# Magnitude totals one tile earlier, an output panel's low part ahead of them, and both layer norms on VectorE, in a decoder block on eight cores

## What was changed

The `pMean` matmuls stand between the first and the second tile of the last value product. `weight_low(O0)` stands ahead of VectorE's wait for the totals. `quantise_up` of the first FFN panel stands ahead of the third tile and its clamp behind the last norm. The norms of attention and FFN are one VectorE operation each, (x - mean) * scale, where they were a ScalarE activation with scale and bias; GpSimd makes only the scale.

```diff
--- before.py
+++ after.py
@@ -145,7 +145,7 @@
     cm_sc = small("cm_sc", [P, 2, 5])
     cm_first = small("cm_first", [P, 2, KT])
     ln_mv = small("ln_mv", [P, 2, TT, 2])
-    ln_sc = small("ln_sc", [P, 2, 4, TT])
+    ln_sc = small("ln_sc", [P, 2, 2, TT])
     nm = small("nm", [P, SLOTS // 2, 2, 4])
     sm = small("sm", [P, SLOTS, GH])
     sums = small("sums", [P, 3, 5])
@@ -659,15 +659,12 @@
             def layernorm_scales(which, groups, stat, chain):
 
                 for a, b in groups:
-                    m, var = ln_mv[:, which, a:b, 0], ln_mv[:, which, a:b, 1]
-                    s = [ln_sc[:, which, i, a:b] for i in range(4)]
+                    var = ln_mv[:, which, a:b, 1]
+                    s = [ln_sc[:, which, i, a:b] for i in range(2)]
                     pool.wait_ge(stat, 2 * b)
-                    chain.mark(g.tensor_tensor(s[2], var, eps[:, 0, a:b], ALU.add))
-                    chain.mark(g.tensor_tensor(s[3], zero[:, a:b], m, ALU.subtract))
+                    chain.mark(g.tensor_tensor(s[1], var, eps[:, 0, a:b], ALU.add))
                     chain.settle()
-                    chain.mark(g.tensor_tensor(s[0], s[2], half[:, a:b], ALU.pow))
-                    chain.settle()
-                    chain.mark(g.tensor_tensor(s[1], s[3], s[0], ALU.mult))
+                    chain.mark(g.tensor_tensor(s[0], s[1], half[:, a:b], ALU.pow))
 
             def quantised(i):
 
@@ -938,11 +935,6 @@
             s.activation(nothing[:, :], zero[:, 0:1], ACT.Exp)
 
 
-            for gi, (a, b) in enumerate(LN_GROUPS):
-                act.wait_ge(xa_scales, 4 * (gi + 1))
-                for tt in range(a, b):
-                    s.activation(xa_xl[:, tt, :], xt[:, 1 + tt, :], ACT.Identity, bias=ln_sc[:, 0, 1, tt:tt + 1],
-                                 scale=ln_sc[:, 0, 0, tt:tt + 1]).then_inc(xa_norm_done, 1)
             for k in range(KT):
                 act.wait_ge(xa_T_done, k + 1)
                 s.activation(xa_hi[:, k, :], xa_pT[k], ACT.Copy).then_inc(xa_hi_done, 1)
@@ -997,11 +989,6 @@
                     raise_late(2 * NI + LATE_STEPS.index(u))
 
 
-            def ff_normalise(tt):
-                act.wait_ge(ff_scales, 4 * (tt + 1))
-                s.activation(ff_xl[:, tt, :], xt[:, 1 + tt, :], ACT.Identity, bias=ln_sc[:, 1, 1, tt:tt + 1],
-                             scale=ln_sc[:, 1, 0, tt:tt + 1]).then_inc(ff_norm_done, 1)
-
             def ff_scale_x(tt):
                 act.wait_ge(xscale, XSC * (tt + 1))
                 s.activation(ff_xl[:, tt, :], ff_xl[:, tt, :], ACT.Identity, bias=magic[:, :],
@@ -1009,7 +996,6 @@
 
             raise_late(2 * NI + 2)
             for tt in range(TT):
-                ff_normalise(tt)
                 if tt in (1, 2):
                     ff_scale_x(tt - 1)
                 if tt == 1:
@@ -1362,13 +1348,13 @@
 
             mlink = Chain(dve, mean_link)
             weight_low(Q1)
+            weight_low(O0)
 
             dve.wait_ge(total_done, 3)
             mlink.mark(v.tensor_scalar(mean[:, :, 0], pMean[:, 0:3], 1.0 / (D * INNER), FLOOR, ALU.mult, ALU.max))
             mlink.settle()
             mlink.mark(v.tensor_scalar(mean[:, :, 2], mean[:, :, 0], 1.0 / 127.0, None, ALU.mult))
             v.reciprocal(mean[:, :, 1], mean[:, :, 0]).then_inc(mean_done, 1)
-            weight_low(O0)
 
 
             def ln_statistics(which, tiles, chain):
@@ -1396,15 +1382,21 @@
                     dve.wait_ge(late_up, i - FFQ_VECTOR + 1)
                 v.tensor_scalar(w, w, MAGIC - 1.0, MAGIC + 1.0, ALU.max, ALU.min).then_inc(clamp_done, 1)
 
+            def xa_normalise(tt):
+                dve.wait_ge(xa_scales, 2 * (tt + 1))
+                v.tensor_scalar(xa_xl[:, tt, :], xt[:, 1 + tt, :], ln_mv[:, 0, tt, 0:1], ln_sc[:, 0, 0, tt:tt + 1],
+                                ALU.subtract, ALU.mult).then_inc(xa_norm_done, 1)
+
             xa_stat = Chain(dve, xa_stats)
             cm_stat.settle()
             for tt in range(TT):
-                if tt == TT - 1:
+                if tt == TT - 2:
                     quantise_up(0)
-                    quantise_clamp(0)
                 dve.wait_ge(val_done, tt + 1)
                 dve.wait_ge(gate_done, tt + 1)
                 v.tensor_tensor(cm_acc[tt], gate[:, tt, :], cm_acc[tt], ALU.mult).then_inc(gv_done, 1)
+                if tt:
+                    xa_normalise(tt - 1)
                 dve.wait_ge(base_done, tt + 1)
                 dve.wait_ge(gv_done, tt + 1)
                 v.tensor_tensor(xt[:, 1 + tt, :], xt[:, 1 + tt, :], cm_acc[tt], ALU.add).then_inc(x1_done, 1)
@@ -1412,6 +1404,9 @@
                     if b == tt + 1:
                         dve.wait_ge(x1_done, b)
                         ln_statistics(0, range(a, b), xa_stat)
+
+            xa_normalise(TT - 1)
+            quantise_clamp(0)
             for k in range(KT):
                 dve.wait_ge(xa_hi_done, k + 1)
                 v.tensor_tensor(xa_lo[:, k, :], xa_pT[k], xa_hi[:, k, :].bitcast(F32),
@@ -1479,6 +1474,9 @@
 
             def x_scales(tt):
                 a = [xs[:, n, tt:tt + 1] for n in range(5)]
+                dve.wait_ge(ff_scales, 2 * (tt + 1))
+                v.tensor_scalar(ff_xl[:, tt, :], xt[:, 1 + tt, :], ln_mv[:, 1, tt, 0:1], ln_sc[:, 1, 0, tt:tt + 1],
+                                ALU.subtract, ALU.mult).then_inc(ff_norm_done, 1)
                 dve.wait_ge(ff_norm_done, tt + 1)
                 xchain.mark(v.tensor_reduce(a[0], ff_xl[:, tt, :], AX_X, ALU.max, apply_absolute_value=True))
                 xchain.settle()
@@ -1809,7 +1807,7 @@
                 wh, wl = w_hi[VAL[n] % RING], w_lo[VAL[n] % RING]
                 kh, kl = k_hi[n % 2], k_lo[n % 2]
                 for tt in range(TT):
-                    if n == 3 and tt == 2:
+                    if n == 3 and tt == 1:
                         pe.wait_ge(consts_done, 1)
                         pe.wait_ge(sums_done, 3)
                         for i in range(3):
```

## What the kernel has to compute

```python
def _layernorm(x, axis=-1, eps=1e-05):
    m = jnp.mean(x, axis=axis, keepdims=True)
    v = jnp.var(x, axis=axis, keepdims=True)
    return (x - m) / jnp.sqrt(v + eps)

# end of the first part (channel mix)
k2 = jnp.square(jax.nn.relu(xk @ W_key2))
r2 = jax.nn.sigmoid(xr @ W_recept2)
return x + r2 * (k2 @ W_value2)

# FFN: weights in three levels, by the mean magnitude of the whole matrix
def _weight_quant(w):
    scale = 1.0 / jnp.clip(jnp.mean(jnp.abs(w)), 1e-05)
    wq = jnp.clip(jnp.round(w * scale), -1.0, 1.0) / scale
    return w + jax.lax.stop_gradient(wq - w)
def _act_quant(x):
    scale = 127.0 / jnp.clip(jnp.max(jnp.abs(x), axis=-1, keepdims=True), 1e-05)
    xq = jnp.clip(jnp.round(x * scale), -128.0, 127.0) / scale
    return x + jax.lax.stop_gradient(xq - x)
gate = jax.nn.silu(_bitlinear(x, w_gate))
up = _bitlinear(x, w_up)
return _bitlinear(gate * up, w_down)

# the block
x = x + _L0_attn_ref(_layernorm(x, axis=-1), ...)
x = x + _L0_xattn_ref(_layernorm(x, axis=-1), ctx_768, Wq, Wk, Wv, Wo, bo)
x = x + _L0_ffn_ref(_layernorm(x, axis=-1), w_gate, w_up, w_down)
```

## Where the time went without the edit

| what | value |
|---|---|
| median of 3 timed runs | 437.12 us (435.95 to 437.5) |
| the profiled execution | 436.6 us |
| its span, slowest core (5) | 434.8 us; all cores 432.7 to 434.8 us |
| PE busy | 397.7 us (91%) |
| DVE busy | 316.6 us (73%) |
| ACT busy | 236.3 us (54%) |
| POOL busy | 128.6 us (30%) |
| PE share of the chain that ended last | 59%, DVE 20%, ACT 7%, POOL 5% |
| granted TensorE clock, core 5, 282.4 to 296 us | 0.73 |
| the same, 296 to 328 us | 0.81 |
| the same, 356 to 381 us | 1.00 |

### One profiled run, no edit

How to read it: one execution, slowest core, us unless ns; L and a number is a source line. 1 busy time by engine, 2 the same in 40 slices (tenths; PEclk the granted TensorE clock), 3 DMA queues, 4 the chain that set the end, 5 groups by cost and what they waited for, 6 DMA issues and landing times.

```text
span 434.8 us, 5152 instructions; the slowest of 8 cores (432.7 to 434.8 us)
## 1 busy us (share of the span) xinstructions
PE 397.7 (91%) x1810; PEld 296.0 (68%) x1810; DVE 316.6 (73%) x546; ACT 236.3 (54%) x436; POOL 128.6 (30%) x150
## 2 busy tenths in 40 slices
PE   0489999999999989999999999969996989999996
PEld 0367888888888458888888888837885547744542
DVE  4698999875999987978555155568757874768663
ACT  1868997746233328447431464035358993536661
POOL 3153036220122350440000000046775662523110
PEclk9989999999999999888888888878888889999999
DMA  7876009903066307453805997211945562000001
GB/s 185 266 197 200 1 19 285 308 38 96 0 151 190 96 2 207 152 149 92 281 15 148 307 269 275 74 41 54 228 108 149 140 192 100 0 2 0 26 24 48
DMA packets 27784, 55.58 MB, mean 128 GB/s; under 512 B 1264, under 2 KB 1648, under 8 KB 27760
## 3 DMA queue, kind: packets, MB, share of 16 engines
q1 hardware_dynamic: 27760, 55.27, 44.3%
HBM read 54.22 MB, written 1.05 MB: 127 GB/s over the span
## 4 chain that ended last, share of the span: by engine, by line
PE 59%; DVE 20%; ACT 7%; issue 7%; POOL 5%; DMA 1%; SPq 0%; POOLq 0%; DVEq 0%; ACTq 0%
PE ps L1824 10%; PE ps L1754 8%; PE ps L1882 6%; PE ps L1614 4%; PE ps L1619 4%; PE ps L1615 4%; PE ps L1758 4%; PE ps L1935 4%; PE ps L1799 3%; DVE tm_ab L1189 2%; PE ps L2021 2%; PE ps L1903 2%; PE ps L1924 2%; DVE tm_xi L1210 2%; PE ps L1911 1%
## 5 line engine op out<-in xcount | busy, mean ns | idle before, releaser
L1614 PE MATMUL ps<-tm_x_hi,w_hi 128*128 128x512 f32 x96 | 40.0, 417 | 5.4 <-ACT tm_x_hi L792 5.4
L1087 DVE TENSOR_TENSOR w_lo<-raw,w_hi 128x2048 fp32r<-128x2048 f32 x15 | 36.7, 2449 | 7.1 <-ACT w_hi L738 7.1
L1615 PE MATMUL ps<-tm_x_hi,w_lo 128*128 128x512 f32 x96 | 39.2, 409 | 0.0
L738 ACT ACTIVATE w_hi<-raw 128x2048 fp32r<-128x2048 f32 x15 | 28.7, 1920 | 11.5 <-PE ps L1824 4.9
L665 POOL TENSOR_TENSOR ln_sc<-ln_mv,eps 128x1 f32<-128x1 f32 x8 | 2.5, 310 | 103.9 <-DVE ln_mv L1380 103.9
L817 ACT ACTIVATE raw<-raw 128x2048 f32<-128x2048 f32 x12 | 23.0, 1914 | 16.7 <-DMA raw<-in_w_down 16.7
L1754 PE MATMUL ps<-cm_x_hi,w_hi 128*128 128x512 f32 x64 | 27.9, 436 | 0.0
L1824 PE MATMUL ps<-w_hi,cm_k_hi 128*128 128x512 f32 x64 | 27.8, 434 | 0.0
L1824 PE MATMUL ps<-w_lo,cm_k_hi 128*128 128x512 f32 x64 | 27.7, 433 | 0.0
L1824 PE MATMUL ps<-w_hi,cm_k_lo 128*128 128x512 f32 x64 | 27.7, 433 | 0.0
L1754 PE MATMUL ps<-cm_x_hi,w_lo 128*128 128x512 f32 x64 | 27.7, 432 | 0.0
(11 more groups left out here) (238 smaller groups left out, 1089.1 us busy)
## 6 DMA issues: line engine op xcount, KB each, us to landing
raw<-in_w_gate SPq DMA_DIRECT2D x8, 1024.0 KB, 7.2
raw<-in_w_up SPq DMA_DIRECT2D x8, 1024.0 KB, 6.8
raw<-in_w_down SPq DMA_DIRECT2D x8, 1024.0 KB, 8.0
raw<-in_w_key SPq DMA_DIRECT2D x5, 1024.0 KB, 7.9
raw<-in_w_value SPq DMA_DIRECT2D x5, 1024.0 KB, 10.3
tm_xi<-in_x SPq DMA_DIRECT2D x2, 1024.0 KB, 12.0
raw<-in_w_q SPq DMA_DIRECT2D x2, 1024.0 KB, 9.2
raw<-in_w_o SPq DMA_DIRECT2D x2, 1024.0 KB, 7.7
```

The costliest lines, as they stand in the source:

```text
L738: s.activation(w_hi[n % RING][:, :, :], raw[home[i]][:, :, :], ACT.Copy).then_inc(hi_done, 1)
L1087: v.tensor_tensor(w_lo[n % RING][:, :, :], raw[home[i]][:, :, :], w_hi[n % RING][:, :, :].bitcast(F32), ALU.subtract).then_inc(lo_done, 1)
L1614: mm(out[:, 0:N[c]], w_hi[i][:, k, cols], xh[k], start=k == 0, stop=False)
L1615: mm(out[:, 0:N[c]], w_lo[i][:, k, cols], xh[k], start=False, stop=False)
```

## On the chip

New time over old: 0.9861, so faster.

The changed kernel takes 430.78 us (median of 4 runs, 430.25 to 431.12) where the kernel before took 437.31 us (median of 4 runs, 435.95 to 437.53). The ratio of the two is 0.9861, with a 95% interval of 0.9846 to 0.9875: 6.1 us faster (the medians themselves lie 6.5 apart). The ratios in this document leave out executions in which the cores of one die have a longer span at a lower granted clock than those of the other, or which took over 1.5% longer than the fastest of their kernel. The profiled execution took 430.25 us, its slowest core 428.5 us.

The account below looks back on a forecast made before the run. VectorE, not TensorE, was taken to set the pace at the end of the channel mix. Gains of 4.0 us there and 1.5 in the FFN make 5.5, less 0.3 for the clock: 431.9 us, range 429.2 to 435.0.

Parts of the forecast that it names:

- The start of the backlog: End of the channel mix: totals one tile earlier, near 272.9 us, and VectorE free for the tiles at 273.5 us.
- VectorE's work from there to its last statistics: End of the channel mix: 14.4 us less 2.2 and the 1.23 us clamp, plus three norms: 12.2 us, ending at 285.7.
- The norm: One layer norm operation on VectorE, estimated at 0.4 us from the clamp's 1.23 us for 2048 elements.
- The step that was too small: After the last value matmul: transposes 5.5 us sooner, but TensorE's remaining work lets queries win only about 4.0 us.
- The step that was too large: FFN start: first Silu no longer held back by ScalarE's fourth norm, TensorE's waits shrink; counted as 1.5 us.
- the price of 0.4 us a norm: FFN: what VectorE pays for each norm it takes over, named beside the 1.5 us counted there.
- the rival: Output matmuls: filled gap keeps the clock at 0.8 through 25 us that ran at 1.0; 6 us lost, 438 us; slower: 0.03.
- The term of 0.3 us for the clock: Whole kernel: 0.3 us taken off the 5.5 us gain for the clock, granted at about 0.8 through attention.

## Afterwards

### Why the prediction was right in its time, and where two of its steps missed

**The main cause.** VectorE's backlog at the end of the channel mix starts earlier and holds less, and TensorE gets the last normalised tile 5 us sooner. Before, VectorE waited 9.50 us for the magnitude totals, did O0's low part after them, and then had four tiles and an FFN panel to do; the stretch from the last value matmul to the first query was 13.9 us, and it is 8.85 us now. With only the totals moved one tile earlier and O0's low part ahead of them, the kernel before became 4.0 us faster (ratio 0.9908) and the stretch fell to 10.0 us. Taken back singly in the changed kernel, the totals lengthened the stretch by 2.75 us, O0's low part by 1.8 us and the FFN panel by 1.05 us, and the ratio to the kernel before rose from 0.9861 to 0.9944, 0.9924 and 0.9888. In the order in which the runs build up, the totals and O0 together give 3.9 us of the stretch, attention's norm 0.1 and the panel's place 1.05.

**The start of the backlog: right.** Forecast were VectorE free at 273.5 us and the last transposes at 287.3 in place of 292.8; after the change VectorE took up the first tile at 273.57 and the transposes started at 287.53, on another core with nearly the same times. What sets VectorE's start now is not the totals but O0's low part, which waited 5.87 us for its high part from ScalarE. VectorE's work from there to its last statistics was forecast at 12.2 us and took 12.4. The norm was forecast at 0.4 us and took 0.55, but the next operation starts 0.46 us after it, so the sum hardly suffers. Two readings in the prediction are slightly off and change nothing: the last transposes started 10.7 us after the last value matmul (292.80 less 282.14), not 10.4, and half the way from 276.18 to 282.4 is 3.1 us, not 3.2. The Trainium skill, in VectorE: DVE Perf Modes, section "The perf-mode tier table (the rule you actually need)", puts a float32 `tensor_scalar` in SBUF at twice the rate of a `tensor_tensor`, with 1227 against 2293 ns for 2048 elements. This trace agrees: the panel's clamp took 1.22 to 1.23 us and O0's low part 2.29 us.

**The step that was too small: what TensorE still has to do.** The prediction cut the gain in this stretch from 5.5 to 4.0 us for TensorE's own work: eight transposes and both halves of the context values (the trace has sixteen transposes of 128x128 there, four for each tile). It doesn't write this sum out; it comes out if the first half keeps the 4.64 us of the slowest core before. That half took 3.33 us after, and the stretch gained 5.05 us. With 1.31 us more there, TensorE would have been ready for the last transposes at about 288.4 us and not at 287.1, 0.9 us behind VectorE's 287.53, and the gain about 4.2 us (an estimate from these rows). The 4.64 us were not the work but the clock. These are the windows of the slowest core before, ahead of these six matmuls and around them, and of the slowest core after (stretch, its length, busy time of PE, PEld, DVE, ACT and POOL, granted clock, DMA share, GB/s):

```profile
282.40:286.20 3.80, 1.41 (x9) 0.99 (x9) 3.56 (x8) 1.62 (x2) 1.43 (x6) 0.81 0.52 129
286.20:290.90 4.70, 4.70 (x10) 1.96 (x9) 4.19 (x6) 0.81 (x1) 2.80 (x6) 0.59 0.00 0
```

```profile
284.00:288.00 4.00, 3.57 (x13) 1.72 (x12) 3.00 (x6) 0.08 (x1) 0.74 (x2) 0.81 0.00 0
```

Ahead of them TensorE was busy for only 1.41 of 3.80 us in the kernel before, waiting for norms, and then ran partly at 1.2 GHz; in the changed kernel it comes from unbroken matmuls at 0.81. The Trainium skill, in TensorE: Matmul & The Clock Gate, section "HAM oscillation — how this bites in real kernels", describes a kernel where idle time between groups of matmuls makes the next group start cold. Core 5 agrees with it (0.59 behind the waits), core 4 of the same execution doesn't: it was busy for the same 1.41 of 3.80 us, its clock stayed at 0.81, and the same six matmuls took 3.33 us. So the work is 3.33 us, with or without the change; why the clock fell on one core and not on the other stays open. Core 4 in the kernel before:

```profile
286.42 3.33 PE L1712 MATMUL ps<-xa_ctx_v,cT 128*128 128x512 f32 x6
290.00 0.75 PE L1848 MATMUL ps<-ident,xa_xl 128*128 128x128 f32 x4 [0.25 <-ACT xa_xl L944]
```

Core 4 had the same 13.9 us as core 5, since the norms came late anyway; so in the first half the lower clock cost nothing before the change. In the second half it does: on core 3 of the same execution the second six matmuls took 4.63 us at 0.58, and that core's stretch was 15.2 us. The duration that the low clock left in the row was not the one to carry over.

**The step that was too large: the FFN.** Counted were 1.5 us for a first Silu no longer held back by the fourth norm. The Silu did start 2.8 us sooner, but from the first gate matmul to the last down matmul the core needs 49.7 us, 0.3 less than before. With the FFN's norm put back on ScalarE the changed kernel needs 49.8 us there, and its ratio to the kernel before, 0.9872, can't be told from the changed kernel's 0.9861. The early start was spent on the way: counted from the first gate matmul, TensorE is 0.94 us ahead of the kernel before at the third gate product, 0.52 where it waits for VectorE's product, and 0.27 at the first down matmul. VectorE's norms of the third and the fourth tile (0.54 us each) now stand in front of the products of the second tile:

```profile
385.02 0.54 DVE L1478 TENSOR_SCALAR ff_xl<-xt,ln_mv,ln_sc 128x512 f32<-128x512 f32 x1
386.88 0.74 DVE L1513 SCALAR_TENSOR_TENSOR ff_G<-ps,xs,ff_S 128x512 f32<-128x512 f32 x1
```

TensorE waits 1.13 and 0.58 us for what comes behind them, where it waited 0.77 and 0.69 before. The two waits before add up to 1.46 us, so a gain of 1.5 us would have needed both gone and nothing in their place. The prediction had named the price of 0.4 us a norm, but the norms fell into the very queue that TensorE waits for. That it is the norms which spent the gain is read from these timelines; no run had the early Silu without them.

**Attention's norm on VectorE: neither gain nor loss.** With early totals and the panel at its old place the stretch is 10.0 us with the norm on ScalarE and 9.9 with it on VectorE. The hop from VectorE to TensorE is shorter: from the start of the last statistics row to the start of the last transposes 1.7 us in the changed kernel against 2.4 before. But each norm stands in the queue ahead of the next tile's statistics. With the late totals, where VectorE has no slack at all, both norms moved alone made the kernel 0.9 us slower (ratio 1.0021).

**The clock, the term and the rival.** The feared outcome, a granted clock of 0.8 through the output matmuls, did not come: it was 1.00 from 350 to 375 us on the slowest core. What did move is where the 0.81 lies. Core 0 before, then core 0 after:

```profile
150.00:185.00 35.00, 33.70 (x160) 24.40 (x160) 31.09 (x52) 17.32 (x26) 12.56 (x18) 1.00 0.39 119
325.00:356.00 31.00, 26.49 (x162) 16.69 (x161) 24.86 (x40) 30.25 (x102) 21.14 (x17) 0.78 0.46 161
356.00:380.00 24.00, 23.85 (x100) 17.58 (x100) 13.19 (x30) 9.11 (x10) 9.56 (x18) 0.92 0.12 44
```

```profile
150.00:185.00 35.00, 33.88 (x157) 25.05 (x156) 31.09 (x52) 17.74 (x26) 12.81 (x17) 0.93 0.42 120
325.00:350.00 25.00, 19.93 (x140) 12.07 (x138) 20.34 (x34) 24.97 (x88) 18.55 (x15) 0.90 0.53 149
350.00:375.00 25.00, 24.57 (x109) 18.17 (x109) 16.89 (x35) 9.49 (x9) 10.69 (x12) 1.00 0.21 64
```

It begins earlier after the change (0.93 against 1.00 in 150 to 185 us, in code that the change doesn't touch) and ends earlier (1.00 against 0.92 in the output matmuls). So the cores reach the channel mix's first value matmul 1.45 us later and need 1.5 us less from the first output matmul to the first gate matmul. It is no effect of the change: in the kernel before, cores 4 and 5 reached that matmul at 206.2 and 206.0 us and the others at 203.5 to 204.1; and with the FFN's norm on ScalarE in the changed kernel, and nothing else altered, the core reaches the channel mix 1.85 us sooner and needs 1.9 us more in the output matmuls, and the time is the same. The term of 0.3 us for the clock had nothing to answer to.

**The sum.** Forecast were 431.9 us and a gain of 5.2; measured were 430.78 and 6.1, within the range of 429.2 to 435.0. The two stretches that the change touches gave 5.05 + 0.3 = 5.35 us, close to the 4.0 + 1.5 that had been added up, because one term was 1.05 too small and the other 1.2 too large: that the total came out so near is in part luck. The rest of the 6.1 us has no source in the change that a run shows. In the profiles the slowest core, which sets the time, was 1.45 us above the median of the cores before (434.8 against 433.35) and 0.45 us after (428.5 against 428.05), but in the other three runs of the changed kernel it was 0.9 to 1.1 above, and in the later runs of the kernel before with all cores at about 0.92 it was 0.3 to 1.6. Core 5 before lost its extra time between the first query and the first output matmul: 60.6 us against 59.1 on core 4, with a granted clock of 0.76 against 1.00 from 350 to 357 us. And in 22 later executions, beside the other kernels, the kernel before took 435.91 and 436.06 us (medians of 13 and 9), not 437.31; against these, 430.78 is 5.1 to 5.3 us less, an estimate, as the changed kernel wasn't run beside them. Why the kernel before took 1.3 us more in the first comparison stays open.

### What to carry to other kernels

Before adding up what an engine's queue holds, look at when it can start: work that doesn't depend on what a queue waits for (here O0's low part, whose high part is there before the totals) belongs in front of the wait, and a small result that a long queue hangs on (six tiny matmuls for the totals) is worth a place one tile earlier on the engine that makes it. Moving an operation to the engine that needs its result shortens the hop, but pays only where that engine has slack; here it was worth 0.1 us in one place and 0.1 to 0.3 in another, and cost 0.9 us in a kernel whose VectorE was already late. A duration read just behind a stall of TensorE belongs to the clock of that moment: compare the granted clock of the stretch, or a core where it did not fall, before using it for a kernel in which the stall is gone.

### What the runs showed of the hardware

- The lower clock behind a stall differs from core to core in one execution of one program: behind the same waits (busy for 1.41 of 3.80 us) the same six matmuls took 4.64 us at a granted clock of 0.59 on core 5 and 3.33 us at 0.81 on core 4 of the kernel before.
- The stretch with a granted clock of 0.81 can lie earlier or later in nearly the same program without a change in the time: 1.85 us sooner at one mark, 1.9 us more behind another.
- Some cores hardly have it. In the kernel with only the totals and O0's low part moved, cores 2 and 3 had a mean granted clock of 0.988 and 0.979 and spans of 415.8 us; the other six had 0.92 to 0.93 and 428.9 to 429.5 us. The time is that of the slowest core, so a few cores without it gain nothing.
- A `tensor_scalar` of 512 float32 elements with two per-partition operands took 0.52 to 0.55 us on VectorE; ScalarE took 0.81 us for the same norm.
